# Rotary products straight from the projection banks in cross attention, and expert weights spread by transfers instead of products

## The edit

In cross attention, the copies of q and k to SBUF are gone: VectorE reads both rotary products' input from the banks KVP and QP. The sine product is one 128x512 operation instead of two of 128x256 (the sine table's halves are swapped, and GpSimd adds the halves crosswise in two operations). The add moves to the turn of the projection, the scaling by the norms stays at a lag of 8 turns, and ropeA has 12 buffers instead of 4. TensorE waits with the next projection for the rotary products (`roped`) instead of the copies. The transposes alternate between two banks, one of which was the bank of the normalised tokens, and ScalarE takes the exponential between a turn's two copies of transposes. The mask's product covers the 64 own keys of a chunk (256 columns instead of 512).

In the expert stage, the block's combine weights go to DRAM, and for each unit two transfers spread the rows of its two experts over the partitions into one of four SBUF buffers; the selection product, its matrix and bank CW are gone. The units wait 15 turns before the weighing starts, not 14, and the router of the later blocks starts two turns sooner.

```diff
 def cross_stage(core, w, jobs=(), first=0):
-    QP, KVP, TQ, SC, PT, O, ACC, LNB = range(8)
+    QP, KVP, SC, PT, O, ACC = range(6)
+    TQ = (6, 7)
...
+        def made(s, u):
+            return CROSS_TURNS * s + (0, 2, 1, 3, 4, 5)[u]
+        def flip_bank(s, u):
+            return TQ[(7 * s + (0, 1, 3, 4, 5, 6)[u]) % 2]
...
         @block.tensor
...
+            def flip(i, s, u, alive):
+                n = CROSS_TURNS * s + u
+                pe.wait_ge(scaled.sem, scaled.at(i, n + 1))
+                if u != 3:
+                    pe.wait_ge(turn_kept.sem, turn_kept.at(i, n if u == 2 else n - 1))
...
-                        pe.wait_ge(kv_kept.sem, kv_kept.at(i, k))
+                        if g in (1, 2):
+                            pe.wait_ge(roped.sem, roped.at(i, made(s, g - 1) + 1))
+                        else:
+                            pe.wait_ge(v_kept.sem, v_kept.at(i, 2 * s + g // 3))
...
-                        pe.wait_ge(q_kept.sem, q_kept.at(i, k))
-                        pe.wait_ge(squared.sem, squared.at(i, CROSS_TURNS * s + min(g, 2) + g))
+                        pe.wait_ge(roped.sem, roped.at(i, made(s, g + 1) + 1 if g > 0 else CROSS_TURNS * s))
...
-                        nc.tensor.matmul(ps[:, SC, :], ident[:, :], mask[:, :, :].rearrange("p a b -> p (a b)"), start=True, stop=False, skip_group_check=True)
+                        nc.tensor.matmul(ps[:, SC, :].rearrange("p (c m) -> p c m", c=4)[:, :, S:CROSS_KEYS], ident[:, :], mask[:, :, :], start=True, stop=False, skip_group_check=True)
...
         @block.scalar
...
-                            nc.scalar.activation(ks[:, g, :], ps[:, KVP, :], ACT.Copy)
...
-                        nc.scalar.activation(qs[:, s % 2, g, :], ps[:, QP, :], ACT.Copy).then_inc(q_kept.sem, 1)
...
         @block.vector
...
+                            dve.wait_ge(squared.sem, squared.at(i, n + 1))
-                                for a, b in ((0, half), (half, 0)):
-                                    last = nc.vector.tensor_tensor(b4[:, :, a:a + half], s4[:, :, b:b + half],
-                                                                   tab[:, 1, a:a + half].unsqueeze(1).broadcast_to([P, CROSS_REP, half]), ALU.mult)
+                                last = nc.vector.tensor_tensor(b4, s4, tab[:, 1, :].unsqueeze(1).broadcast_to([P, CROSS_REP, CROSS_HD]), ALU.mult)
...
         @block.gpsimd
...
-                                nc.gpsimd.tensor_tensor(a, a, ropeB[:, n % 2, :], ALU.add).then_inc(joined.sem, 1)
+                                nc.gpsimd.tensor_tensor(a4[:, :, 0:half], a4[:, :, 0:half], b4[:, :, half:CROSS_HD], ALU.add)
+                                nc.gpsimd.tensor_tensor(a4[:, :, half:CROSS_HD], a4[:, :, half:CROSS_HD], b4[:, :, 0:half], ALU.add).then_inc(joined.sem, 1)
...
-MOE_AHEAD = 14
+MOE_AHEAD = 15
-MOE_ROUTE_FIRST, MOE_ROUTE_AT = 11, 8
+MOE_ROUTE_FIRST, MOE_ROUTE_AT = 11, 6
+MOE_SPREAD = 4
 def moe_stage(core, w):
...
         @block.sync
...
+            for b in range(MOE_ALL):
+                j, ee = b // MOE_UNITS, b % MOE_UNITS
+                if ee == 0:
+                    sp.wait_ge(s_cwkept, j + 1)
+                    sp.dma_start(cw_rows[j], cwT).then_inc(s_cwout, 16)
+                    sp.wait_ge(s_cwout, 16 * (j + 1))
+                if b >= MOE_SPREAD:
+                    sp.wait_ge(s_weighed, b - MOE_SPREAD + 1)
+                first = ee * P // MOE_FF
+                cut = (first + 1) * MOE_FF - ee * P
+                sp.dma_start(spread_cw[0:cut, b % MOE_SPREAD], cw_rows[j, first].partition_broadcast(cut)).then_inc(s_cw[b % MOE_SPREAD], 16)
+                sp.dma_start(spread_cw[cut:P, b % MOE_SPREAD], cw_rows[j, first + 1].partition_broadcast(P - cut)).then_inc(s_cw[b % MOE_SPREAD], 16)
...
         @block.tensor
...
-                pe.wait_ge(s_weighed, b)
-                nc.tensor.matmul(ps[:, CW, :], select[0:2 * MOE_EXPERTS, ee, :], cwT[0:2 * MOE_EXPERTS, j % 2, :], start=True, stop=True).then_inc(s_cw, 1)
...
         @block.vector
...
-                nc.vector.tensor_tensor(hv, ps[:, CW, :], hv, ALU.mult).then_inc(s_weighed, 1)
+                nc.vector.tensor_tensor(hv, spread_cw[:, b % MOE_SPREAD], hv, ALU.mult).then_inc(s_weighed, 1)
```

More of the change, by code:

```diff
@@ L668, in cross_stage @@
         table = sb("table", [P, 2, 2, CROSS_HD], F32)
-        mask = sb("mask", [P, 4, CROSS_KEYS], BF16)
-        maskf = sb("maskf", [P, CROSS_KEYS], F32)
+        mask = sb("mask", [P, 4, S], BF16)
+        maskf = sb("maskf", [P, S], F32)
         ident = sb("ident", [P, P], BF16)
@@ L692, in _ @@
             credit(pe, xn_turned, kv_ready, q_ready, turned, scored, p_turned, mixed, projected)
+            def flip(i, s, u, alive):
[3 more added lines that the diff above has]
+                    pe.wait_ge(turn_kept.sem, turn_kept.at(i, n if u == 2 else n - 1))
+                elif alive(CROSS_KVH * (s + 2)):
+                    pe.wait_ge(x_lo.sem, x_lo.at(i, s + 3))
+                for r in range(CROSS_REP):
+                    last = nc.tensor.transpose(ps[:, flip_bank(s, u), r * P:(r + 1) * P], ropeA[:, made(s, u) % CROSS_RING, r * CROSS_HD:(r + 1) * CROSS_HD], core.ident[:, :])
+                last.then_inc(turned.sem, 1)
             def body(i, alive):
@@ L698, in body @@
                         pe.wait_ge(xn.sem, xn.at(i, s + 1))
-                        pe.wait_ge(x_lo.sem, x_lo.at(i, s))
+                        pe.wait_ge(turn_kept.sem, turn_kept.at(i, CROSS_TURNS * (s - 2) + 1))
                         for c in range(KD):
-                            last = nc.tensor.transpose(ps[:, LNB, c * P:(c + 1) * P], xnorm[:, s % 2, c * P:(c + 1) * P], core.ident[:, :])
+                            last = nc.tensor.transpose(ps[:, TQ[s % 2], c * P:(c + 1) * P], xnorm[:, s % 2, c * P:(c + 1) * P], core.ident[:, :])
                         last.then_inc(xn_turned.sem, 1)
@@ L747, in body @@
                         for u in turns_at(g)[0:1]:
[L748 to L753, removed]
+                            flip(i, s, u, alive)
                     k, s, g = unit(t, L_OUT)
@@ L776, in _, with keep_turn @@
         def _(act):
-            credit(act, x_hi, kv_kept, q_kept, squared, turn_kept, exped, pT_kept, o_hi)
+            credit(act, x_hi, v_kept, squared, turn_kept, exped, pT_kept, o_hi)
+            def keep_turn(i, s, u):
+                act.wait_ge(turned.sem, turned.at(i, CROSS_TURNS * s + u + 1))
+                bank = ps[:, flip_bank(s, u), :]
+                if u < 2:
+                    act.wait_ge(scored.sem, scored.at(i, CROSS_KVH * (s - 1)))
+                    nc.scalar.activation(kT[:, s % 2, :, :, u * S:(u + 1) * S], bank.rearrange("p (g b m) -> p g b m", g=CROSS_KVH, b=2), ACT.Copy).then_inc(turn_kept.sem, 1)
+                else:
+                    kq = CROSS_KVH * s + u - 2
+                    act.wait_ge(scored.sem, scored.at(i, kq - 1))
+                    nc.scalar.activation(qT[:, kq % 2].rearrange("p b (r q) -> p r b q", r=CROSS_REP),
+                                         bank.rearrange("p (r b q) -> p r b q", r=CROSS_REP, b=2), ACT.Copy).then_inc(turn_kept.sem, 1)
             def body(i, alive):
@@ L802, in body @@
                             nc.scalar.activation(v[half * S:(half + 1) * S, s % SUBS, 0, :], ps[0:S, KVP, :], ACT.Copy)
-                            nc.scalar.activation(v[half * S:(half + 1) * S, s % SUBS, 1, :], ps[S:P, KVP, :], ACT.Copy).then_inc(kv_kept.sem, 1)
+                            nc.scalar.activation(v[half * S:(half + 1) * S, s % SUBS, 1, :], ps[S:P, KVP, :], ACT.Copy).then_inc(v_kept.sem, 1)
                         act.wait_ge(q_ready.sem, q_ready.at(i, k + 1))
-                        n = CROSS_TURNS * s + min(g + 1, 2) + g
-                        act.wait_ge(roped.sem, roped.at(i, CROSS_TURNS * (s - 2) + g + 3))
-                        nc.scalar.activation(qs[:, s % 2, g, :], ps[:, QP, :], ACT.Copy).then_inc(q_kept.sem, 1)
+                        n = made(s, g + 2)
                         act.wait_ge(summed.sem, summed.at(i, n - 1))
                         nc.scalar.activation(square[:, n % 2, :], ps[:, QP, :], ACT.Square, scale=CROSS_SCALE).then_inc(squared.sem, 1)
[L810 to L814, removed]
                     k, s, g = unit(t, L_MIX)
@@ L827, in body @@
                     if alive(k):
[L828 to L839, removed]
+                        for u in turns_at(g)[0:1]:
+                            keep_turn(i, s, u)
+                    k, s, g = unit(t, L_SCORE)
+                    if alive(k):
+                        act.wait_ge(shifted.sem, shifted.at(i, k + 1))
+                        act.wait_ge(probs.sem, probs.at(i, k - 1))
+                        nc.scalar.activation(e[:, k % 2], shift[:, k % 2], ACT.Exp, scale=CROSS_SCALE).then_inc(exped.sem, 1)
+                    k, s, g = unit(t, L_FLIP)
+                    if alive(k):
+                        for u in turns_at(g)[1:2]:
```

(62 more changed lines are left out.)

52 lines of the change are left out of this document (18 added, 34 removed).

## The computation

```python
def cross(x, ctx):                      # _L0_xattn_ref
    q, k, v = x @ wq, x @ wk, x @ wv    # 16, 4, 4 heads of 128
    q, k = rms_norm(q, q_norm_w), rms_norm(k, k_norm_w)
    k_ctx, v_ctx = rms_norm(ctx @ wk_ctx, k_norm_w), ctx @ wv_ctx
    q = q * cos + rotate_half(q) * sin
    k = k * cos + rotate_half(k) * sin
    k_full, v_full = concat(k_ctx, k), concat(v_ctx, v)
    mask = concat(zeros(L, T), causal)
    p = softmax(q @ k_full.T / sqrt(128) + mask)
    return (p @ v_full) @ wo

def moe(x):                             # _L1_ffn_ref
    combine = router(x)                 # top 8 of 32, rerouted by similarity
    for e in range(32):
        g, u = split(x @ wgu[e].T)
        y = y + (silu(g) * u) @ wd[e].T * combine[:, e]
    return y
```

## Where the time went without the edit

| what | before |
|---|---|
| median of three executions | 2126.32 us |
| profiled execution | 2121.68 us, span 2119.9 us |
| TensorE, VectorE, ScalarE, GpSimd busy in the span | 1764.0, 1622.3, 1081.8, 747.1 us |
| 640 to 680 us (cross attention): TensorE, VectorE, ScalarE, GpSimd busy | 37.19, 37.82, 21.99, 23.15 of 40 us, granted clock 1.00 |
| 680 to 720 us (cross attention): the same | 33.88, 33.41, 22.00, 24.32 of 40 us, granted clock 0.91 |
| 1840 to 1880 us (experts): the same | 40.00, 27.87, 14.02, 0.00 of 40 us, granted clock 1.00 |
| 1880 to 1920 us (experts): the same | 38.90, 25.98, 11.52, 0.00 of 40 us, granted clock 1.00 |

### Profiler output for the unedited kernel

One profiled execution on the slowest core, in us unless ns is written; L12 is line 12 of the kernel. 1 busy time (PEld: TensorE's weight loads), 2 busy tenths in 40 slices (PEclk: granted clock), 3 DMA queues, 4 the chain that ended last, 5 costly groups with the idle time before them and its releaser, 6 DMA issues. The chain is left out here.

```text
span 2119.9 us, 43272 instructions
## 1 busy us (share of the span) xinstructions
PE 1764.0 (83%) x15747; PEld 1014.9 (48%) x15840; DVE 1622.3 (77%) x2943; ACT 1081.8 (51%) x2152; POOL 747.1 (35%) x859
## 2 busy tenths in 40 slices
PE   5999997789898899877865773777777589999998
PEld 2665664366666666644442441222222245555554
DVE  5766666799899899849886996999997377575744
ACT  3666564555565555433324761888888233323222
POOL 4543311666566565558663333122221000000000
PEclk9999999899999999989987995999999799999999
DMA  9511001000000000011101110121211100000000
GB/s 236 148 36 41 27 2 35 29 10 14 10 11 9 6 9 1 1 54 56 50 21 35 42 34 27 45 60 52 60 51 39 30 1 1 11 1 11 1 11 11
DMA packets 71397, 70.36 MB, mean 33 GB/s; under 512 B 14224, under 2 KB 60048, under 8 KB 71184
## 3 DMA queue, kind: packets, MB, share of 16 engines
q1 hardware_dynamic: 67440, 63.14, 10.9%
q10 hardware_dynamic: 2976, 2.32, 0.4%
q0 software_dynamic: 768, 2.10, 0.3%
HBM read 54.16 MB, written 9.96 MB: 30 GB/s over the span
## 5 line engine op out<-in xcount | busy, mean ns | idle before, releaser
L205 PE MATMUL ps<-arena 128*128 128x512 f16 (+6 forms) x6403 | 1125.1, 327 | 71.0 <-POOL arena L1057 21.0
L205 PEld LDWEIGHTS ps<-arena 128*128 128x128 f16 (+1 forms) x6464 | 601.0, 100 | 465.2 <-issue 84.0
L1462 DVE TENSOR_REDUCE arena<-ps 128x4 f32<-128x1024 f32 x256 | 304.7, 1217 | 22.2 <-PE ps L1375 22.2
L1445 ACT ACTIVATE arena<-ps 128x512 f32<-128x512 f32 x512 | 278.6, 598 | 84.1 <-PE ps L1383 61.1
L1375 PE MATMUL ps<-arena 31*128 31x256 f16 x1024 | 103.3, 278 | 90.5 <-ACT arena L1445 53.6
L1430 PE MATMUL ps<-arena 128*32 128x256 f32 x2048 | 164.0, 392 | 2.6 <-ACT arena L1452 0.6
L2063 ACT ACTIVATE arena<-ps 128x512 f32<-128x512 f32 x96 | 57.3, 597 | 194.5 <-PE ps L205 194.1
L957 POOL TENSOR_TENSOR arena<-arena 128x512 f32<-128x512 f32 x80 | 107.6, 1345 | 98.3 <-DVE arena L883 98.0
L962 POOL TENSOR_TENSOR arena<-arena 128x512 f32<-128x512 f32 x96 | 105.8, 1102 | 95.2 <-DVE arena L879 89.0
L2199 DVE TENSOR_TENSOR arena<-ps,arena 128x512 f32<-128x512 f32 x96 | 66.3, 690 | 90.4 <-PE ps L1985 89.8
L1375 PEld LDWEIGHTS ps<-arena 31*128 31x128 f16 x1024 | 34.9, 92 | 207.0 <-DVE arena L1462 153.0
(11 more groups left out here) (206 smaller groups left out, 3049.6 us busy)
## 6 DMA issues: line engine op xcount, KB each, us to landing
arena<-in_L_ffn_gate_up_proj SPq DMA_DIRECT2D x12, 512.0 KB, 3.8
ch_out<-arena SPq DMA_DIRECT2D x32, 128.0 KB
arena<-in_L_ffn_down_proj SPq DMA_DIRECT2D x6, 512.0 KB, 3.6
ch_keys<-arena SPq DMA_DIRECT2D x48, 64.0 KB, 2.0
arena<-ch_keys SPq DMA_DIRECT2D x64, 48.0 KB
arena<-arena SPq DMA_DIRECT2D x192, 16.0 KB
arena<-in_x ACTq DMA_DIRECT2D x4, 512.0 KB
arena<-in_L_attn_wv_codes SPq DMA_DIRECT2D x8, 256.0 KB
```

What stands on the lines that cost most here:

```text
L205: last = nc.tensor.matmul(out, a, b, start=start and n == 0, stop=stop and n == len(pairs) - 1, skip_group_check=not group)
L1445: nc.scalar.activation(pT[:, b % 3, g], ps[:, T[n % len(T)], :].rearrange("p (u t) -> p u t", u=KD), ACT.Exp, scale=CH_SCALE).then_inc(s_e ...
L1462: nc.vector.tensor_reduce(m[:, half % 2, 2 * half_pair:2 * half_pair + 2, j, :], ps[:, bank(user):bank(user) + 2, :].rearrange("p g (u s) ...
```

## Expected

The prediction took TensorE and VectorE as both near full in cross attention and TensorE as full in the expert stage. 2126 minus 35 (cross attention) minus 21 (expert stage) gave about 2070 us, range 2035 to 2105 us.

## On the chip

The kernel now needs 5.6% less time.

The changed kernel takes 2004.49 us (median of four, 2003.32 to 2009.06) against 2124.9 us of the kernel before in the same comparison: the ratio is 0.944, 95% interval 0.942 to 0.9459, some 120 us. The forecast was 2070 us.

A forecast was written before the change was run, and what follows sets the result against it.

The forecast's parts named there:

- Two banks should take most of that away: Cross attention: a second bank removes most of TensorE's idle time before a turn's second transposes, some 39 us over the stage.
- VectorE has to follow: Cross attention: VectorE, busy 37.82 of 40 us, must keep up with TensorE; its work falls by 47 us in 440 us.
- 47 us less: Cross attention, VectorE in 440 us: 134 products from PSUM (92.6 us) replace half products (88.1 us) and SBUF products (52.0 us).
- 12 us of new waits: Cross attention: projection banks are held until VectorE is through, in a fixed order, which adds 12 us of waits.
- the strongest case for a slower end: Cross attention: TensorE waits for both rotary products every unit, 88 us, with no gain from the turns; 2186 us, slower 0.09.
- 0.21 to 0.23 us times 96: Expert stage: the selection product leaves TensorE's full stream, saving 20 to 22 us, taken as 21 us.
- at most 0.237 us: Expert stage, TensorE: 1644 products of 512 columns in 389 us, so at most 0.237 us each, router's share included.
- They should stay hidden: Expert stage: the transfers have some 4 us a unit and four buffers, so they should stay hidden.

## Looking back

### Why the forecast had the direction right and the size wrong

The change saved 120 us where 56 were forecast: 77 us in cross attention (35 forecast), 38 us in the expert stage (21 forecast).

**The main cause: in cross attention two limits stood side by side, and the change took both away.** One was VectorE's time: with its rotary products reading ScalarE's copies in SBUF instead of the projection banks in PSUM, the changed kernel took 2059.41 us, 50 us more than with the same copies made and not read (2009.56 us). The other was ScalarE's order: with the exponential alone put back in front of its copies, the changed kernel took 2059.27 us, 55 us more than the change. Each undoes over half of the 77 us, so they do not add up: with one limit left, it takes back most of what the other frees. From the kernel before it looks the other way round. With VectorE's sine product made whole and nothing else, it became 10 us faster. With the waits taken away and VectorE's work left (two banks for the transposes, the exponential behind a turn's first copy, two buffers for the key copies), it became 22 us faster.

**"Two banks should take most of that away", some 39 us: this step failed.** TensorE's idle time stood before the second transposes of a turn, and the forecast read their single bank as the cause. With two banks alone the kernel before took 2119.68 us against 2122.31, which cannot be told from no change, and TensorE waited as long in front of another line (25.3 us in 360 us, 25.6 before). With one bank put back, the changed kernel lost 6 us. The wait named where TensorE stood. In the kernel before, ScalarE, which empties the bank, stood in front of the exponential until VectorE had shifted the scores, 1.6 us in each of 55 times in 440 us. The exponential's move, told in a half sentence of the change, was in no term of the sum, and it was worth 55 us when undone in the changed kernel; alone on the kernel before it was not tried, so that ScalarE's lateness came from it there is read from the trace. The direction came out right partly by luck: the idle time that the forecast counted did go (TensorE went from 90% to 99% busy), but not by way of the bank.

**"VectorE has to follow", "47 us less" of its work in 440 us: the mechanism was right, the size low, and the term left out of the sum.** The 47 us are 0.85 us a unit; measured were 1.18 (7.17 less 5.99). The rotary products gave 0.88 of it, at 0.69 and 0.68 us each as forecast. Most of the rest, 0.29 us, is work that was not touched, the inverse root of the norms: its second step, on 24 integers a partition, took 0.90 us on average before, each time beside an operation of GpSimd, and 0.18 us after, where GpSimd stood idle. The forecast took VectorE only as something that must keep up, and added no time for it; undoing the products' new source alone cost 50 us.

**"12 us of new waits": they came at the start only, and cost nothing that shows.** The banks are held until both products are through, but TensorE has other work between a unit's query projection and the next unit's key or value projection, 4.5 us of it in one turn of the timeline (600.38 to 604.87 us). Between 440 and 800 us no wait of TensorE for the rotary products is listed, and TensorE is 99% busy. While the pipeline fills, before 440 us, such waits come to 11.2 us, yet the first reduction of the scores starts at 407.1 us and before the change at 407.9. So the strongest case for a slower end, 1.4 us a unit, did not occur.

**"0.21 to 0.23 us times 96", 20 to 22 us for the selection product: mis-sized, it cost 0.40 us** (38.2 us by 96; in the timeline a unit takes 4.32 us with it and the same products 3.90 us without it). It had 64 rows, all its neighbours 128, and its weight load and the next one were not hidden. With 128 rows of which half are zeros, the kernel before became 14 us faster, and the stretch from the first to the last product of gate and up went from 433.6 to 418.0 us; the other 22.6 us come to 0.235 us a product, near what the forecast had priced. The forecast held its duration of 0.386 us to be more than its share of the stream; "at most 0.237 us" assumed that a product costs by its columns alone.

**"They should stay hidden": right.** The transfers took about 3 us and VectorE waited for one once, 1.0 us. With the expert stage's change alone the kernel took 2082.88 us against 2122.31.

What stays open: on the kernel before, the exponential's place, the second bank and the second buffer of the key copies were not tried apart from each other except for the bank. The half mask and GpSimd's new order were not tried alone; the distance from the mask's product to the next fell from 0.22 to 0.11 us, 7 us in 64 units. The mean granted clock in cross attention rose from 0.97 to 1.00 of full speed; by an estimate, 3% of TensorE's 7.09 busy us in 64 units, this is at most some 14 us of the 77, and no run separates it from the rest. In the expert stage the longer lag and the earlier router were not tried apart from the transfers.

### What to carry to other kernels

An engine that waits in its fixed order for a slow neighbour passes the wait on to all that stands behind it; before giving the waiting engine a second buffer, look at what its releaser was doing at that moment, and move the instruction whose input comes late behind those that others wait for. Where two engines are each near full or in step, try the parts both alone on the old kernel and undone on the new one: here part of VectorE's relief gave 10 us alone and the removed waits 22 us, while VectorE's reading from the banks and the exponential's place were worth 50 and 55 us when undone. And price a matmul by the distance to the next one in the timeline, not by its columns, when its rows differ from its neighbours'.

### What the runs showed of the hardware

A 128x512 f32 product on VectorE with both inputs in SBUF (the whole sine product alone, on the kernel before) took, between 440 and 800 us, 0.68 to 0.69 us where it ran alone and 1.15 to 1.53 us where an operation of GpSimd ran beside it; its mean was 1.08 us. With one input in PSUM both rotary products took 0.67 to 0.69 us in the changed kernel, beside GpSimd or not. The Trainium skill's page "SBUF — State Buffer", section "SBUF: two separate sides", says that VectorE and GpSimd share a pair of SBUF ports as an exclusive lock, which a VectorE operation with two SBUF inputs contends for against a GpSimd operation that reads SBUF, and that the one that comes second stands still for the whole instruction of the other. The traces agree as far as they go: VectorE's product of 1.53 us (613.11 to 614.64 us) began 0.26 us after one of GpSimd's (612.85 to 614.08 us) and ended 0.56 us after it, and that one took 1.23 us where its kind took 1.04 us by the median.

A matmul of 64 rows between ones of 128 made TensorE's stream 0.16 us longer than one of 128 rows (15.6 us by 96): its weight load and the next one started only with their own products, at a load time of 92 against 100 ns. The Trainium skill's page "TensorE: Matmul & The Clock Gate", section "Step-by-step: what each phase is for", says that weight loads are pulled ahead of running matmuls when the row groups do not conflict or the load goes to the background buffer, and that the row count does not matter for a load. The load's own duration nearly agrees. The load of 64 rows was not pulled ahead here, and the one of 128 rows was. So the page's conditions seem not to have been met with 64 rows; no run shows why.
